# Splitting the next head's weights at the end of a head step instead of in its middle

## The chip, the cores and the metric

The kernel runs on one core of a Trainium2 chip. The metric is the device time of one execution in microseconds. The core's engines work side by side and meet through semaphores: PE (TensorE, matrix products and transposes), ACT (ScalarE), DVE (VectorE), POOL (GpSimd) and SP (SyncE, here the queue that issues DMAs). Each engine takes its own instructions in the order in which they are written.

## The reference

A two-layer decoder on 64 sequences of 64 tokens with 256 features, in float32. The change lies in the first attention, a linear attention with a decay and a gate, 16 heads of 128 channels:

```python
q = hidden_states @ Wq ; k = hidden_states @ Wk ; v = hidden_states @ Wv
beta = sigmoid(hidden_states @ Wb + bb)
gate = silu(hidden_states @ Wg)
q = layernorm(silu(causal_dwconv(q, qconv_w, qconv_b)).reshape(B, L, H, DK), qn_w, qn_b)
k = layernorm(silu(causal_dwconv(k, kconv_w, kconv_b)).reshape(B, L, H, DK), kn_w, kn_b)
# per time step and head:
S = (1 - b) * S + b * (v[:, None] * k[None, :]) ; o = S @ q
x = x + (o * gate) @ Wo            # x entered through a layernorm
```

Behind it stand a recurrence over the context, a mixture of 8 experts, and a second layer with windowed attention, cross attention and a feed-forward part. None of these is touched.

## The kernel before

The function `linear_attention` holds the first attention. The 4096 tokens form 8 blocks of 512, and within a block the 16 heads follow each other, so there are 128 head steps and two that lead in. `run_steps` calls `step(a)` once for each on every engine, in groups of four heads; `a.index(d)` is the number of the head that lies d steps ahead (negative: behind). I number the steps from -2 to 127. One step works on several heads at once: it projects and convolves head n+2, normalises head n+1, forms scores and outputs of head n, and projects the output of head n-1. `a.p` and `a.q` are the two parities by which buffers alternate.

Each weight and each activation is kept as a sum of two parts of the type fp32r, a high and a low one, and a product takes three passes, high by high, high by low and low by high (`split_product`, L411). The weights come from memory whole, once, in the first block (`a.opening`). There ACT copies them to the high part (`high_part`, L543), POOL subtracts that from the original (`low_part`, L292), and SP stores both parts; the other seven blocks load them ready. The buffers `wqk`, `wg`, `wo` and `wv` hold the parts; `raw_qk`, `raw_g`, `raw_o` and `raw_v` the whole weights. In step n the q/k weights of head n+3, the gate weights of head n+1, the output weights of head n and, in every second step, the value weights of a pair of heads are split. So q/k splits stand in steps -2 to 12. `split_here(d)` says whether the head d steps ahead still lies in the first block.

The PE part of a step: PQ and PK (q and k of head n+2 as channels by tokens), the gate into X, the values into X, the output projection into Y, the scores, the transposes of q (`forward` into TQ, `back` into PQ), the weighted sum, and the transposes of k (`forward` into TK, `back` into PK). On ACT, `front` copies PQ and PK to `cq` and `ck`, `conv_sigmoid` makes `tq` and `tk`, `normalise` makes `nq` and `nk` from TQ and TK (L596), and `leave` makes `hq` and `hk` from PQ and PK (L602). DVE adds the other taps of the convolution and takes the statistics. POOL multiplies for silu (L341), forms the beta rows `dm` (L319) and the inverse deviations (`hrs` L328, `hnb` L331).

PQ and PK serve twice: for the products of the new head and for the transposes of an older one. So the first product of a step waits for `leave` of the step before and for its weights:

```python
def proj(a, i):
    if a.has(0): pe.wait_ge(s_hat, a.index(0) * 2 + 1 + i)
    if i == 0: arrived(a, 2, ..., qk_lo, a.index(3), qk_in[p])   # first block: the low part
```

The order of the work is what is written in each engine's `step`.

Of the kernel before, what the change touches and what calls it, by code (L numbers as in the profile page):

```python
# [81 lines left out]
def linear_attention(nc, new_sem, x_sb, ident, x_in, w_qk, w_v, w_g, w_o, w_taps, w_beta, b_beta, ln_cols, qk_parts, g_parts, o_parts, v_parts, decays):  # L82
# [4 lines left out]
    with ExitStack() as ctx:  # L87
# [181 lines left out]
        @block.gpsimd  # L269
        def _(pool):  # L270
            made = 0

            def done(ins):
                nonlocal made
                ins.then_inc(masks, 1)
                made += 1
                pool.wait_ge(masks, made)

            def select(view, base, pattern):
                done(nc.gpsimd.affine_select(out=view, in_=view, compare_op=ALU.not_equal, fill=1.0, base=base, pattern=pattern,  # L280
                                             channel_multiplier=1))

            done(nc.gpsimd.memset(ident, 0.0))
            select(ident, 0, [[-1, P]])
            done(nc.gpsimd.memset(neghalf[:], -0.5))
            done(nc.gpsimd.memset(diag[:], 0.0))
            select(diag[:], 0, [[0, BT], [-1, SEQ]])
            select(diag[:], -SEQ, [[0, BT], [-1, SEQ]])

            def low_part(w, raw, high, low, m):  # L290
                pool.wait_ge(high, m + 1)
                nc.gpsimd.tensor_tensor(out=w[:, 1, :], in0=raw[:], in1=w[:, 0, :].bitcast(F32), op=ALU.subtract).then_inc(low, 1)  # L292

            low_part(wqk[0], raw_qk[0], qk_hi, qk_lo, 0)
            low_part(wv[0], raw_v, v_hi, v_lo, 0)

            def x_rstd(b):
                pool.wait_ge(xvar, b + 1)
                tiles = slice(b * BT, (b + 1) * BT)
                nc.gpsimd.tensor_tensor(out=rs[:, tiles], in0=ve[:, tiles], in1=neghalf[:, 0:BT], op=ALU.pow).then_inc(xrstd, 1)  # L300

            def x_low(b):
                pool.wait_ge(xhi, b + 1)
                s = slice(b * BLK, (b + 1) * BLK)
                nc.gpsimd.tensor_tensor(out=x_lo[:, :, s], in0=xw[b % 2], in1=x_hi[:, :, s].bitcast(F32), op=ALU.subtract).then_inc(xlo, 1)

            x_rstd(0)
            for b in range(BLOCKS):
                if b + 1 < BLOCKS:
                    x_rstd(b + 1)  # L310
                x_low(b)
            pool.wait_ge(zset, BLOCKS)

            def rows_of_beta(a):
                m, q = a.index(1), a.q
                if a.has(-1):
                    pool.wait_ge(s_em, a.index(0))
                tiles = bass.ds(a.block(1) * BT, BT)
                nc.gpsimd.tensor_tensor(out=dm[q][:], in0=diag[:], in1=beta[:, tiles, bass.ds(a.head(1), 1)].to_broadcast([P, BT, SEQ]),  # L319
                                        op=ALU.mult).then_inc(s_dm, 1)  # L320

            def rstd(m, q):
                pool.wait_ge(s_hstat, 8 * m + 8)
                nc.gpsimd.tensor_tensor(out=hm[q][:, 3, :], in0=hst[q][:, :, 1], in1=hst[q][:, :, 4], op=ALU.add).then_inc(s_hsum, 1)
                pool.wait_ge(s_hsum, m + 1)
                nc.gpsimd.tensor_tensor(out=hm[q][:, 4, :], in0=hm[q][:, 3, :], in1=neghalf[:], op=ALU.mult).then_inc(s_hmean, 1)
                pool.wait_ge(s_hvar, m + 1)
                nc.gpsimd.tensor_tensor(out=hrs[q][:], in0=hve[q][:], in1=neghalf[:], op=ALU.pow).then_inc(s_hrstd, 1)  # L328
                pool.wait_ge(s_hmean, m + 1)
                pool.wait_ge(s_hrstd, m + 1)  # L330
                nc.gpsimd.tensor_tensor(out=hnb[q][:], in0=hm[q][:, 4, :], in1=hrs[q][:], op=ALU.mult).then_inc(s_hnb, 1)  # L331

            def out_low(m, q):
                pool.wait_ge(og_hi, m + 1)
                nc.gpsimd.tensor_tensor(out=og_parts[q][:, 1, :], in0=og[q][:], in1=og_parts[q][:, 0, :].bitcast(F32),  # L335
                                        op=ALU.subtract).then_inc(og_lo, 1)

            def silu(m, p):
                for i in range(2):
                    pool.wait_ge(s_sig, 2 * m + 1 + i)  # L340
                    nc.gpsimd.tensor_tensor(out=t[i][p][:], in0=c[i][p][:], in1=t[i][p][:], op=ALU.mult).then_inc(s_silu, 1)  # L341

            def step(a):
                if a.has(1):
                    rows_of_beta(a)
                    rstd(a.index(1), a.q)
                if a.has(-1):
                    out_low(a.index(-1), a.q)
                if a.has(3) and a.split_here(3):
                    low_part(wqk[a.q], raw_qk[a.q], qk_hi, qk_lo, a.index(3))  # L350
                if a.has(2):
                    silu(a.index(2), a.p)
                if a.has(1) and a.split_here(1):
                    low_part(wg[a.q], raw_g[a.q], g_hi, g_lo, a.index(1))
                if a.has(0) and a.opening:
                    low_part(wo[a.p], raw_o, o_hi, o_lo, a.index(0))
                if a.p == 0 and a.split_here(4):
                    low_part(wv[a.r // 2], raw_v, v_hi, v_lo, a.pair(4))

            run_steps(pool, step)  # L360
            n = BLOCKS * H0 - 1
            out_low(n, n % 2)
# [176 lines left out]
        def _(act):  # L539

            def high_part(w, raw, landed, count, high):
                act.wait_ge(landed, count)
                nc.scalar.activation(w[:, 0, :], raw[:], ACT.Copy).then_inc(high, 1)  # L543
# [42 lines left out]
            def conv_sigmoid(a, i):  # L586
                m, p = a.index(2), a.p
                act.wait_ge(s_conv, m * 6 + 3 + 3 * i)
                nc.scalar.activation(t[i][p][:], c[i][p][:], ACT.Sigmoid).then_inc(s_sig, 1)  # L589
# [21 lines left out]
            def step(a):  # L611
                n, p, q = a.n, a.p, a.q
                if a.has(2):
                    front(a, 0)
                if a.has(-1):
                    out_high(a.index(-1), q, a.has(-3), a.index(-2))
                if a.has(2):
                    front(a, 1)
                if a.has(3) and a.split_here(3):
                    if a.has(1):  # L620
                        act.wait_ge(s_qk, a.index(2) * 2)
                        act.wait_ge(qk_kept[q], a.pair(3) * 16)
                    high_part(wqk[q], raw_qk[q], raw_qk_in[q], (a.pair(3) + 1) * 16, qk_hi)
                if a.has(1) and a.split_here(1):
                    if a.has(-1):
                        act.wait_ge(s_g, a.index(0))
                        act.wait_ge(g_kept[q], a.pair(1) * 16)
                    high_part(wg[q], raw_g[q], raw_g_in[q], (a.pair(1) + 1) * 16, g_hi)
                if a.has(1):
                    normalise(a, 0)  # L630
                if a.has(2):
                    conv_sigmoid(a, 0)
                    act.wait_ge(s_v, a.index(3))
                    of = (a.r // 2 + 1) % 2
                    nc.scalar.activation(vs[of][:, 2 * p:2 * p + 2, :], XB.rearrange("p (j n) -> p j n", j=2), ACT.Copy).then_inc(s_vc, 1)
                if a.has(0):
                    act.wait_ge(s_g, a.index(1))
                    nc.scalar.activation(tg[p][:], XA, ACT.Sigmoid).then_inc(s_tg, 1)
                if a.has(2):
                    conv_sigmoid(a, 1)  # L640
                if a.has(0) and a.opening:
                    if a.has(-2):
                        act.wait_ge(s_y, a.index(-1))
                        act.wait_ge(o_kept[p], a.pair(0) * 16)
                    high_part(wo[p], raw_o, raw_o_in, a.index(1) * 16, o_hi)
                if p == 0 and a.split_here(4):
                    to = a.r // 2
                    if a.has(0):
                        act.wait_ge(s_v, a.index(2))
                        act.wait_ge(v_kept[to], (a.quad + (a.r // 2) + (1 - to)) * 16)  # L650
                    high_part(wv[to], raw_v, raw_v_in, (a.pair(4) + 1) * 16, v_hi)
                if a.has(1):
                    normalise(a, 1)
                    leave(a, 0)
                    leave(a, 1)

            run_steps(act, step)
            n = BLOCKS * H0 - 1
# [1776 lines left out]
```

## Time and profile before

| | us |
|---|---|
| median of three runs (3262.07 to 3266.35) | 3263.92 |
| the profiled execution | 3266.35 |
| its span on the core | 3264.6 |
| PE busy in the span | 2844.9 (87%) |
| DVE busy | 2640.3 (81%) |
| POOL busy | 2138.2 (65%) |
| ACT busy | 1875.3 (57%) |

The span is the time from the first to the last instruction in the trace; the execution has 1.75 us around it. Busy shares are means over stages that differ. Slices of the span show where the stages lie:

```profile
## 2 busy tenths in 40 slices
PE   6999999999999999996783999457888888888878
POOL 5986666666666666663667000288989899888880
PEclk9999999999999999998885999668999999999999
```

Each slice is 81.6 us, and a digit is the busy share in tenths. The first attention fills slices 1 to 18. Its first block, with the splits, lies in slices 1 to 3 (53 to 254 us), and POOL's digits 9 and 8 there stand out from the 6 of the later blocks. PEclk is the clock granted to PE in tenths of 2.4 GHz.

### The profile page before, as it was taken

Reading aid. Unit: us, or ns where it says so; the run is one execution under the profiler, and the core shown is the slowest. Engines: PE = TensorE matmul, PEld = TensorE weight load, DVE = VectorE, ACT = ScalarE, POOL = GpSimd, SP = SyncE. Lnnn points to the kernel's source line nnn. Section 1 sums busy time; section 2 is a strip of 40 time slices with the busy share of each in tenths; the row PEclk is TensorE's granted clock in tenths of the full one; section 3 lists DMA queues with packets and bytes.
Section 4 is the critical chain, followed back from the end, with each engine's and each line's share of the span. In section 5 each row is a group of like instructions: output and inputs, shape, how many; then the busy total and the mean of one; then the engine's idle time right before and its main releaser. Section 6 shows DMA issues by size and latency. Waiting matters only on the chain. (4 is left out here: it accounts for less than half of the span.)

```text
span 3264.6 us, 68652 instructions
## 1 busy us (share of the span) xinstructions
PE 2844.9 (87%) x21864; PEld 2295.6 (70%) x21864; DVE 2640.3 (81%) x5789; ACT 1875.3 (57%) x4021; POOL 2138.2 (65%) x2618
## 2 busy tenths in 40 slices
PE   6999999999999999996783999457888888888878
PEld 3888888888888888884442677345666666666667
DVE  6888888888888888883766666378999999999973
ACT  5888778787877787772332333234444444444432
POOL 5986666666666666663667000288989899888880
PEclk9999999999999999998885999668999999999999
DMA  4555444444444444434122222200000000000000
GB/s 141 184 190 161 139 133 141 137 135 142 140 138 134 142 132 152 133 105 160 59 78 81 75 77 72 102 14 17 20 21 17 25 18 22 21 22 20 11 9 11
DMA packets 178643, 288.03 MB, mean 88 GB/s; under 512 B 42256, under 2 KB 103833, under 8 KB 177708
## 3 DMA queue, kind: packets, MB, share of 16 engines
q1 hardware_dynamic: 172206, 267.46, 25.4%
q0 software_dynamic: 6144, 16.79, 1.6%
q8 instruction: 170, 2.79, 0.4%
q14 instruction: 123, 1.00, 0.1%
HBM read 221.99 MB, written 53.78 MB: 84 GB/s over the span
## 5 line engine op out<-in xcount | busy, mean ns | idle before, releaser
L1735 POOL TENSOR_TENSOR l_prod<-l_sco,l_kv 128x256 f32<-128x256 f32 x512 | 442.3, 904 | 87.4 <-DVE l_sco L2238 87.4
L1728 POOL TENSOR_TENSOR l_prod<-l_q,l_kv 128x256 f32<-128x256 f32 x512 | 363.8, 748 | 8.9 <-DVE l_att L2246 6.1
L717 DVE SCALAR_TENSOR_TENSOR a_cq<-a_PQ,a_taps,a_cq 128x504 f32<-128x504 f32 (+2 forms) x384 | 281.9, 734 | 77.2 <-ACT a_cq L583 68.1
L717 DVE SCALAR_TENSOR_TENSOR a_ck<-a_PK,a_taps,a_ck 128x504 f32<-128x504 f32 (+2 forms) x384 | 280.8, 731 | 10.3 <-ACT a_ck L583 1.1
L341 POOL TENSOR_TENSOR a_tq<-a_cq,a_tq 128x512 f32<-128x512 f32 x128 | 166.1, 1298 | 133.6 <-ACT a_tq L589 133.5
L328 POOL TENSOR_TENSOR a_hrs<-a_hve,a_neghalf 128x8 f32<-128x8 f32 x128 | 209.7, 1638 | 25.7 <-DVE a_hve L734 25.1
L484 PE MATMUL a_Y<-a_wo,a_og_parts 128*128 128x256 f32 x1536 | 205.9, 284 | 5.0 <-POOL a_og_parts L335 5.0
L411 PEld LDWEIGHTS a_X<-a_wv,a_xb 128*128 128x128 f32 x1536 | 199.9, 188 | 12.1 <-issue 1.2
L411 PE MATMUL a_PQ<-a_x_hi,a_wqk 128*128 (+1 forms) x512 | 197.8, 427 | 12.1 <-issue 11.4
L411 PE MATMUL a_X<-a_wv,a_xb 128*128 128x256 f32 x1536 | 204.2, 282 | 0.8 <-DMA a_xb<-a_x_lo 0.8
L341 POOL TENSOR_TENSOR a_tk<-a_ck,a_tk 128x512 f32<-128x512 f32 x128 | 163.2, 1275 | 63.3 <-ACT a_tk L589 63.3
L484 PEld LDWEIGHTS a_Y<-a_wo,a_og_parts 128*128 128x128 f32 x1536 | 194.6, 192 | 6.0 <-issue 5.9
L596 ACT ACTIVATE a_nq<-a_TQ,a_hnb,a_hrs 128x128 f32<-128x128 f32 x512 | 192.5, 463 | 1.5 <-POOL a_hnb L331 1.0
L596 ACT ACTIVATE a_nk<-a_TK,a_hnb,a_hrs 128x128 f32<-128x128 f32 x512 | 191.6, 458 | 0.0
L602 ACT ACTIVATE a_hk<-a_PK,a_lncol 128x512 f32<-128x512 f32 x128 | 99.9, 781 | 154.8 <-PE a_PK L503 154.8
L411 PE MATMUL a_X<-a_x_hi,a_wg 128*128 (+1 forms) x512 | 184.0, 400 | 2.3 <-DVE a_og L742 2.3
L411 PE MATMUL a_PK<-a_x_hi,a_wqk 128*128 (+1 forms) x512 | 185.1, 402 | 0.0
L335 POOL TENSOR_TENSOR a_og_parts<-a_og,a_og_parts 128x512 fp32r<-128x512 f32 x128 | 166.4, 1300 | 22.2 <-ACT a_og_parts L609 22.2
L1690 POOL MEMSET l_neghalf<- 128x2 f32 x1 | 0.1, 100 | 253.9 <-POOLq L2325 253.9
L2246 DVE TENSOR_REDUCE l_att<-l_prod 128x64 f32<-128x1024 f32 x128 | 150.3, 1208 | 12.7 <-POOL l_prod L1735 12.6
L583 ACT ACTIVATE a_cq<-a_PQ,a_taps 128x512 f32<-128x512 f32 x128 | 99.9, 780 | 104.1 <-PE a_PQ L411 104.1
L771 DVE TENSOR_TENSOR_SCAN a_em<-a_dr,a_dm 128x256 f32<-128x256 f32 x128 | 158.9, 1241 | 0.0
(400 smaller groups left out, 8549.0 us busy)
## 6 DMA issues: line engine op xcount, KB each, us to landing
a_wqk<-qk_parts SPq DMA_DIRECT2D x112, 512.0 KB, 3.3
a_wv<-v_parts SPq DMA_DIRECT2D x56, 512.0 KB, 3.7
a_wg<-g_parts SPq DMA_DIRECT2D x112, 256.0 KB, 3.3
a_wo<-o_parts SPq DMA_DIRECT2D x112, 256.0 KB, 2.9
a_dr<-decays SPq DMA_DIRECT2D x256, 64.0 KB, 2.6
m_hs<-sorted_rows SPq DMA_DIRECT2D x72, 128.0 KB, 2.0
sorted_outs<-m_ys SPq DMA_DIRECT2D x72, 128.0 KB, 1.7
qk_parts<-a_wqk SPq DMA_DIRECT2D x16, 512.0 KB, 3.1
```

What stands on the lines that cost most here:

```text
L328: nc.gpsimd.tensor_tensor(out=hrs[q][:], in0=hve[q][:], in1=neghalf[:], op=ALU.pow).then_inc(s_hrstd, 1)
L335: nc.gpsimd.tensor_tensor(out=og_parts[q][:, 1, :], in0=og[q][:], in1=og_parts[q][:, 0, :].bitcast(F32), op=ALU.subtract).then_inc(og_lo, 1)
L341: nc.gpsimd.tensor_tensor(out=t[i][p][:], in0=c[i][p][:], in1=t[i][p][:], op=ALU.mult).then_inc(s_silu, 1)
L411: last = nc.tensor.matmul(out, lhs(i, k), rhs(j, k), start=at_pass == PASSES[0], stop=at_pass == PASSES[-1])
L484: last = nc.tensor.matmul(Y[:, j, :], og_parts[p][:, i, j * P:(j + 1) * P], wo[p][:, w, :], start=first and j % 2 == 0 and k == 0, stop=Tr ...
L583: nc.scalar.activation(c[i][p][:], PB[i][:], ACT.Identity, bias=taps[p][:, bias:bias + 1], scale=taps[p][:, tap + KW - 1:tap + KW]).then_i ...
L596: nc.scalar.activation(nrm[i][q][:, j, :], TB[i][:, j, :], ACT.Identity, bias=hnb[q][:, k:k + 1], scale=hrs[q][:, k:k + 1]).then_inc(s_nor ...
L717: nc.vector.scalar_tensor_tensor(out=acc, in0=src, scalar=taps[p][:, tap + k:tap + k + 1], in1=acc, op0=ALU.mult, op1=ALU.add).then_inc(s_ ...
L771: nc.vector.tensor_tensor_scan(out=flat(em[q]), data0=flat(dr[q]), data1=flat(dm[q]), initial=0.0, op0=ALU.mult, op1=ALU.add).then_inc(s_e ...
L1728: nc.gpsimd.tensor_tensor(out=prod[:, h], in0=qv[:, h:h + 1, :].to_broadcast([P, H, HD]), in1=kk, op=ALU.mult).then_inc(S("E_pqk"), 1)
L1735: nc.gpsimd.tensor_tensor(out=prod[:, h], in0=sco[:, h:h + 1, :].to_broadcast([P, HD, H]), in1=vv, op=ALU.mult).then_inc(S("E_pav"), 1)
L2246: nc.vector.reduce_sum(att[:].rearrange("p (h d) -> p h d", d=HD)[:, 4 * k:4 * k + 4, :], prod[:, 4 * k:4 * k + 4], axis=AX).then_inc(S("E ...
```

## The change

On ACT the two copies to the high parts of the q/k and gate weights go from behind `front(a, 1)` to the end of the step. `normalise(a, 1)` and both `leave` go ahead of all four high parts. On POOL the low part of the q/k weights goes behind `silu`. All else, each wait included, stays. In the blocks after the first, no split is made and the order is what it was.

```diff
@@ -346,10 +346,10 @@
                     rstd(a.index(1), a.q)
                 if a.has(-1):
                     out_low(a.index(-1), a.q)
+                if a.has(2):
+                    silu(a.index(2), a.p)
                 if a.has(3) and a.split_here(3):
                     low_part(wqk[a.q], raw_qk[a.q], qk_hi, qk_lo, a.index(3))
-                if a.has(2):
-                    silu(a.index(2), a.p)
                 if a.has(1) and a.split_here(1):
                     low_part(wg[a.q], raw_g[a.q], g_hi, g_lo, a.index(1))
                 if a.has(0) and a.opening:
@@ -616,16 +616,6 @@
                     out_high(a.index(-1), q, a.has(-3), a.index(-2))
                 if a.has(2):
                     front(a, 1)
-                if a.has(3) and a.split_here(3):
-                    if a.has(1):
-                        act.wait_ge(s_qk, a.index(2) * 2)
-                        act.wait_ge(qk_kept[q], a.pair(3) * 16)
-                    high_part(wqk[q], raw_qk[q], raw_qk_in[q], (a.pair(3) + 1) * 16, qk_hi)
-                if a.has(1) and a.split_here(1):
-                    if a.has(-1):
-                        act.wait_ge(s_g, a.index(0))
-                        act.wait_ge(g_kept[q], a.pair(1) * 16)
-                    high_part(wg[q], raw_g[q], raw_g_in[q], (a.pair(1) + 1) * 16, g_hi)
                 if a.has(1):
                     normalise(a, 0)
                 if a.has(2):
@@ -638,6 +628,20 @@
                     nc.scalar.activation(tg[p][:], XA, ACT.Sigmoid).then_inc(s_tg, 1)
                 if a.has(2):
                     conv_sigmoid(a, 1)
+                if a.has(1):
+                    normalise(a, 1)
+                    leave(a, 0)
+                    leave(a, 1)
+                if a.has(3) and a.split_here(3):
+                    if a.has(1):
+                        act.wait_ge(s_qk, a.index(2) * 2)
+                        act.wait_ge(qk_kept[q], a.pair(3) * 16)
+                    high_part(wqk[q], raw_qk[q], raw_qk_in[q], (a.pair(3) + 1) * 16, qk_hi)
+                if a.has(1) and a.split_here(1):
+                    if a.has(-1):
+                        act.wait_ge(s_g, a.index(0))
+                        act.wait_ge(g_kept[q], a.pair(1) * 16)
+                    high_part(wg[q], raw_g[q], raw_g_in[q], (a.pair(1) + 1) * 16, g_hi)
                 if a.has(0) and a.opening:
                     if a.has(-2):
                         act.wait_ge(s_y, a.index(-1))
@@ -649,10 +653,6 @@
                         act.wait_ge(s_v, a.index(2))
                         act.wait_ge(v_kept[to], (a.quad + (a.r // 2) + (1 - to)) * 16)
                     high_part(wv[to], raw_v, raw_v_in, (a.pair(4) + 1) * 16, v_hi)
-                if a.has(1):
-                    normalise(a, 1)
-                    leave(a, 0)
-                    leave(a, 1)
 
             run_steps(act, step)
             n = BLOCKS * H0 - 1
```

Step 2, with all four splits, on ACT before, from the copy of PK to the first `leave` (`a_t..` are the sigmoids, `a_n..` the normalised heads, `a_h..` what `leave` makes):

```order
L583 ACTIVATE a_ck<-a_PK,a_taps 128x512
L543 ACTIVATE a_wqk<-a_raw_qk 128x512
L543 ACTIVATE a_wg<-a_raw_g 128x256
L596 ACTIVATE a_nq<-a_TQ,a_hnb,a_hrs 128x128 x4
L589 ACTIVATE a_tq<-a_cq 128x512
L635 ACTIVATE a_vs<-a_X 128x512
L638 ACTIVATE a_tg<-a_X 128x512
L589 ACTIVATE a_tk<-a_ck 128x512
L543 ACTIVATE a_wo<-a_raw_o 128x256
L543 ACTIVATE a_wv<-a_raw_v 128x512
L596 ACTIVATE a_nk<-a_TK,a_hnb,a_hrs 128x128 x4
L602 ACTIVATE a_hq<-a_PQ,a_lncol 128x512
```

And after the change, from the first instruction behind the copy of PK:

```order
L596 ACTIVATE a_nq<-a_TQ,a_hnb,a_hrs 128x128 x4
L589 ACTIVATE a_tq<-a_cq 128x512
L625 ACTIVATE a_vs<-a_X 128x512
L628 ACTIVATE a_tg<-a_X 128x512
L589 ACTIVATE a_tk<-a_ck 128x512
L596 ACTIVATE a_nk<-a_TK,a_hnb,a_hrs 128x128 x4
L602 ACTIVATE a_hq<-a_PQ,a_lncol 128x512
L602 ACTIVATE a_hk<-a_PK,a_lncol 128x512
L543 ACTIVATE a_wqk<-a_raw_qk 128x512
L543 ACTIVATE a_wg<-a_raw_g 128x256
L543 ACTIVATE a_wo<-a_raw_o 128x256
L543 ACTIVATE a_wv<-a_raw_v 128x512
```

The high parts of wqk and wg have moved from ahead of `nq` to behind `hk`, and those of wo and wv from ahead of `nk` to behind them.

POOL in the same step before, from the low part of the output projection's input:

```order
L335 TENSOR_TENSOR a_og_parts<-a_og,a_og_parts 128x512
L292 TENSOR_TENSOR a_wqk<-a_raw_qk,a_wqk 128x512
L341 TENSOR_TENSOR a_tq<-a_cq,a_tq 128x512
L341 TENSOR_TENSOR a_tk<-a_ck,a_tk 128x512
L292 TENSOR_TENSOR a_wg<-a_raw_g,a_wg 128x256
L292 TENSOR_TENSOR a_wo<-a_raw_o,a_wo 128x256
L292 TENSOR_TENSOR a_wv<-a_raw_v,a_wv 128x512
L319 TENSOR_TENSOR a_dm<-a_diag,a_beta 128x256
```

And after:

```order
L335 TENSOR_TENSOR a_og_parts<-a_og,a_og_parts 128x512
L341 TENSOR_TENSOR a_tq<-a_cq,a_tq 128x512
L341 TENSOR_TENSOR a_tk<-a_ck,a_tk 128x512
L292 TENSOR_TENSOR a_wqk<-a_raw_qk,a_wqk 128x512
L292 TENSOR_TENSOR a_wg<-a_raw_g,a_wg 128x256
L292 TENSOR_TENSOR a_wo<-a_raw_o,a_wo 128x256
L292 TENSOR_TENSOR a_wv<-a_raw_v,a_wv 128x512
L319 TENSOR_TENSOR a_dm<-a_diag,a_beta 128x256
```

The low part of wqk has moved from ahead of the two silu products to behind them; it is still ahead of the other low parts.

## Rows read from the trace of the kernel before

**Rows 1.** Busy time by stretch: us, PE PEld DVE ACT POOL busy, PEclk, DMA share, GB/s.

```profile
110.00:121.00 11.00, 10.72 (x91) 9.37 (x90) 9.94 (x22) 9.50 (x21) 10.50 (x13) 1.00 0.70 228
414.00:427.00 13.00, 13.00 (x116) 11.35 (x114) 11.03 (x27) 9.65 (x19) 8.29 (x10) 1.00 0.31 94
781.00:786.00 5.00, 4.73 (x11) 3.76 (x12) 1.67 (x4) 1.30 (x2) 2.25 (x4) 0.50 0.46 163
```

**Rows 2.** Timeline of PE, first matmul of steps 0, 5, 13, 14: start us, us, engine.

```profile
75.79 0.78 PE L411 MATMUL a_PQ<-a_x_hi,a_wqk 128*128 128x512 f32 x1
132.66 0.48 PE L411 MATMUL a_PQ<-a_x_hi,a_wqk 128*128 128x512 f32 x1
222.37 0.48 PE L411 MATMUL a_PQ<-a_x_hi,a_wqk 128*128 128x512 f32 x1
233.12 0.48 PE L411 MATMUL a_PQ<-a_x_hi,a_wqk 128*128 128x512 f32 x1
```

**Rows 3.** Timeline of all engines: handoffs in step 0, two copies in step 4, its end.

```profile
80.24 0.62 ACT L543 ACTIVATE a_wqk<-a_raw_qk 128x512 fp32r<-128x512 f32 x1
80.94 1.29 POOL L292 TENSOR_TENSOR a_wqk<-a_raw_qk,a_wqk 128x512 fp32r<-128x512 f32 x1 [1.93 <-ACT a_wqk L543]
83.16 1.27 POOL L341 TENSOR_TENSOR a_tq<-a_cq,a_tq 128x512 f32<-128x512 f32 x1 [0.93 <-ACT a_tq L589]
84.58 0.63 PE L494 MATMUL a_TQ<-ident,a_tq 128*128 128x128 f32 x4 [0.27 <-POOL a_tq L341]
...
123.07 0.78 ACT L583 ACTIVATE a_cq<-a_PQ,a_taps 128x512 f32<-128x512 f32 x1 [0.62 <-PE a_PQ L411]
123.75 0.62 ACT L609 ACTIVATE a_og_parts<-a_og 128x512 fp32r<-128x512 f32 x1
132.31 0.60 PE L503 MATMUL a_PK<-ident,a_nk 128*128 128x128 f32 x4
132.95 0.78 ACT L602 ACTIVATE a_hk<-a_PK,a_lncol 128x512 f32<-128x512 f32 x1 [0.58 <-PE a_PK L503]
```

**Rows 4.** Timeline of PE at block boundaries and at the end of the stage.

```profile
429.10 0.79 PE L411 MATMUL a_PQ<-a_x_hi,a_wqk 128*128 x1 [2.09 <-issue]
441.32 0.48 PE L411 MATMUL a_PQ<-a_x_hi,a_wqk 128*128 x1
452.17 0.48 PE L411 MATMUL a_PQ<-a_x_hi,a_wqk 128*128 x1
...
781.27 0.79 PE L411 MATMUL a_PQ<-a_x_hi,a_wqk 128*128 x1 [2.28 <-issue]
794.77 0.48 PE L411 MATMUL a_PQ<-a_x_hi,a_wqk 128*128 x1
...
1464.09 0.50 PE L411 MATMUL a_X<-a_x_hi,a_wg 128*128 128x512 f32 x1 [1.87 <-DVE a_og L742]
1474.19 1.66 PE L484 MATMUL a_Y<-a_wo,a_og_parts 128*128 128x256 f32 x12 [0.95 <-POOL a_og_parts L335]
1480.98 2.90 PE L484 MATMUL a_Y<-a_wo,a_og_parts 128*128 128x256 f32 x12 [2.89 <-POOL a_og_parts L335]
```

**Rows 5.** POOL's wg and wo (ns min/median/max); dm, hnb, nq in step 5; step -1.

```profile
L292 POOL TENSOR_TENSOR a_wg<-a_raw_g,a_wg x16: 734/1114/1122, 74.0 to 242.1; 128x256 fp32r<-128x256 f32 x16
L292 POOL TENSOR_TENSOR a_wo<-a_raw_o,a_wo x16: 722/726/1114, 87.0 to 252.8; 128x256 fp32r<-128x256 f32 x16
...
133.79 0.63 POOL L319 TENSOR_TENSOR a_dm<-a_diag,a_beta 128x256 f32<-128x256 f32 x1
136.75 0.21 POOL L331 TENSOR_TENSOR a_hnb<-a_hm,a_hrs 128x8 f32<-128x8 f32 x1
137.55 1.50 ACT L596 ACTIVATE a_nq<-a_TQ,a_hnb,a_hrs 128x128 f32<-128x128 f32 x4
...
72.97 0.63 PE L494 MATMUL a_TQ<-ident,a_tq 128*128 128x128 f32 x4 [3.73 <-POOL a_tq L341]
```

**Rows 6.** DMA issues: KB each, median us from issue to landing.

```profile
a_raw_qk<-in_w_qk_dram SPq DMA_DIRECT2D x16, 256.0 KB, 4.3
```

## The prediction

> **Forecast: slower, about 3335 us, some 71 us (2.2%) above the median of before.**
>
> **What bounds the kernel now.** I read the busy time by stretch first, because the change touches only the sixteen heads of the first block. In that stretch PE is busy 10.72 of 11.00 us and POOL 10.50; in an undisturbed stretch of a later block PE is busy all 13.00 of 13.00 us and POOL 8.29 [rows 1]. So PE bounds both, and in the first block POOL, which also makes the low parts of the weights, stands close behind it. Next I read the timeline of PE for the first matmul of PQ, which opens each step. Step 0 opens at 75.79 us and step 13 at 222.37: 146.6 us for thirteen steps, 11.28 each [rows 2]. Step 13, which no longer splits q/k weights, takes 233.12 - 222.37 = 10.75. So all that splitting costs only about 0.5 us a step today: it lies beside PE work. Last I read the end of one step in the timeline of all engines, since that is where the change puts the work [rows 3].
>
> **What is moved.** Nothing is added or removed. On ACT the high parts of wqk (0.62 us [rows 3]) and of the half as wide wg leave the middle of the step, and with those of wo and wv they now stand behind nk, hq and hk, the last copies of the step. On POOL the low part of wqk goes behind the two silu products. PE keeps its order. Its next instruction after the transposes into PK is the first matmul of the next step's PQ, and that waits for the low part of the very wqk that this step splits. There are two wqk buffers and the split is for the next head, so there is no spare step in which to be late. The waits of each instruction are the same as before; what changes is what they are queued behind: the high part behind hk, which itself waits for PE's last transposes, and PE's next step behind the low part. The chain is closed, and PE stands still in it.
>
> **Term 1, the tail.** At the end of step 4 PE's transposes into PK run from 132.31 to 132.91, and hk starts at 132.95: 0.04 [rows 3]. An ACT copy from PSUM of 0.78 frees the next one after 123.75 - 123.07 = 0.68. The high part lasts 0.62. From its end to POOL's start, where POOL stood waiting for it, is 80.94 - 80.86 = 0.08. The low part lasts 1.29. From POOL's end to PE's matmul, where PE stood waiting, is 84.58 - 84.43 = 0.15. So PE restarts 0.04 + 0.68 + 0.62 + 0.08 + 1.29 + 0.15 = 2.86 us after its last transpose, at 135.77, where before it started step 5 at 132.66 (overlapping the last transposes) [rows 2]: 3.11 us late. Nothing covers it: PE has no other instruction ahead of that matmul in its order. The low parts of wg, wo and wv stand behind that of wqk on POOL, but are wanted only 3 us or more into the next step. The raw weights land 4.3 us after their issue [rows 6], and that issue is nearly a whole step ahead of the split, so no DMA becomes late; SP's queue meets only semaphores that are due by then.
>
> **Term 2, the clock.** A PE that stands still for 2.86 us does not come back at full speed, as this trace shows at the block boundaries, where the same body of work follows a pause for another reason. Each of the five boundaries has such a pause; the rows show those of 2.09 and 2.28 us, and the other three lie near them. In each the clock falls, in one of the five a little after the restart. The first matmul takes 0.79 us instead of 0.48 [rows 4], and over 781 to 786 the granted clock is 0.50, that is 1.2 GHz; ahead of a boundary it is 1.00, 2.4 GHz [rows 1]. The step behind such a pause takes 12.22 us in two of the five (429.10 to 441.32) and 13.50 in three (781.27 to 794.77) [rows 4]. Mean: (2 x 12.22 + 3 x 13.50) / 5 = 12.99, against 10.85 for the one after it (441.32 to 452.17). A pause of 2.89 us at 1480.98 shows the same: twelve 256-column matmuls take 2.90 us, where they took 1.66 shortly before [rows 4]. A pause of 1.87 us at 1464.09 left the clock up: the first matmul takes 0.50 [rows 4]. Ours is about as long as the longest of these that let it fall, so I take the fall for every step: 12.99. Ends: 12.22 and 13.50.
>
> The Trainium skill (TensorE: Matmul & The Clock Gate, the section on HAM oscillation) tells of a kernel whose waits between short bursts made the clock fall in every burst; the same page (the section on the HAM clock gate) lets the point of each change depend on a phase that runs free of the kernel. By the rows every pause of our length falls; by that phase some could be spared, and the sum would then lie between the forecast and the first rival below.
>
> **Does the body get shorter?** ACT is rid of the conversions ahead of nq and of nk, and POOL of 1.29 us ahead of silu. That is the gain of the change, but PE's body can fall only to the 10.75 to 10.85 us of an unsplit step, and the 12.99 is already built on such a body. So it is in the term.
>
> **Sum for steps 0 to 12.** Each becomes 12.99 + 3.11 = 16.10; thirteen make 209.3 against 146.6: +62.7.
>
> **The edges.** Step 0 itself starts later by the tail of the step before it, +3.1. The tail of the very first step delays its successor by under 1 us, which is absorbed, as PE waits 3.73 us there for POOL anyway [rows 5]. Step 13 has no tail of wqk, but starts behind one: 12.99 - 10.75 = +2.2. After steps 13, 14 and 15 the low parts of wg and wo (1.11 and 0.73) come behind hk and so ahead of POOL's chain for the normalisation, which lasts 136.96 - 133.79 = 3.2 us from dm to hnb [rows 5]. POOL can begin them about 1.1 us after PE's last transpose (0.04 and 0.68 of hk, then wg's high part, at most 0.4 as half of 0.62 and its start), which puts hnb some 5.7 us into the next step. ACT starts nq 137.55 - 132.66 = 4.9 us into a step now, behind two high parts [rows 2, 5], so without them at about 3.8. Part of that delay shows: I estimate 1.25 us each after steps 13 and 14 and 0.5 after 15, where only wo is left, +3.0. From nothing to twice that is possible. Total: 62.7 + 3.1 + 2.2 + 3.0 = **+71.0 us**. The profiled run took 3266.35 us (span 3264.6 and 1.75 around it), so its counterpart is 3337.4; against the median 3263.92 it is 3334.9. I predict **3335 us**. With the ends of the clock term (12.22 or 13.50 for fourteen steps) the sum is 71.0 - 14 x 0.77 = +60 or 71.0 + 14 x 0.51 = +78, and a longer pause than any at the boundaries may cost a little more: 3322 to 3346 for this case.
>
> **Rivals.**
> 1. *The clock holds.* Then POOL's backlog shows instead: behind the low part of wqk stand wg 1.11, wo 0.73 and, in every second step, wv 1.29, then dm to hnb 3.2. With wv, which is as wide as wqk, hnb ends 1.11 + 0.73 + 1.29 + 3.2 - 0.15 = 6.2 us into the step; with the shortest wg, 0.73 [rows 5], it is 5.8. Without wv it is 4.5 to 4.9, as today. So in every second step ACT starts nq about 1 us later than its 4.9 of today, and with it the end of the body. Body 11.0 us (between 11.28 and 10.75) for seven steps and 11.28 + 1.0 = 12.3 for six, each with the tail: 7 x 14.11 + 6 x 15.41 = 191.2, less 146.6 is +44.6, with the edges 3.1 + 3.0 about +51: 3315 us. If half of the pauses let the clock fall, +60. For it: no pause in the middle of a block has been this long, and the boundaries have a loop's branch in them. Against: five of five, and the pause at 1480.98 has none. Chance of holding wholly or in part 0.18.
> 2. *The clock holds and POOL keeps up*, the body falls to 10.75: 13 x 13.86 = 180.2, +33.6 and 3.1: about 3300 us. Against: the sum of POOL's rows above. 0.03.
> 3. *The clock stays down through the first block.* PE's 10.75 us at half speed are at most 21.5, so 13 x 24.6 = 320, +173: up to 3437 us. Against: the steps behind the boundaries are over in 12.22 and 13.50 us [rows 4], so the clock came back in them, over one unbroken PE stretch as here. 0.03.
> 4. *Faster.* The relief of ACT and POOL in mid-step takes the step from 11.28 to 10.75 and the splits are in time after all: -0.53 x 13 = -7 us, 3257 us. It decides only if the low part of wqk is ready before PE's last transpose, that is if the high part could run at least 2 us before hk; in the new order it stands behind it. 0.02.
> 5. *The change is not felt* (splits of block one outside what the order of the program sets): 3264 us. Against: the instruction order of ACT and POOL is changed in exactly these steps. 0.02.
>
> **Numbers.** The forecast case has 0.72. The range 3306 to 3350 holds its whole spread and nearly all of rival 1; it leaves out rivals 2 to 5 and a longer cold stretch than the rows show. This kernel can be told from no change at about 0.2%, 6.5 us. Faster 0.02, same 0.02, slower 0.96.
>
> **What would show it.** In the changed profile steps 0 to 13 should open about 16 us apart, with a PE pause of 2.8 to 2.9 us before the first PQ matmul, put down to POOL wqk, and POOL's wqk put down to ACT wqk straight after hk. The granted clock should read about 0.8 over the first block, and 0.5 in the first 3 to 6 us of a step. ACT should stand longer ahead of cq. From step 17 on everything should lie later by a constant. If the pause is there and the PQ matmuls last 0.40, rival 1 holds: steps then alternate between 14.1 and 15.4 us. If the steps open 11 us apart, the chain is not closed as I read it and the forecast is wrong at its root.

## The result and the profile after

The changed kernel takes 3324.2 us (median of 4 runs, 3323.2 to 3331.0) against 3265.1 for the kernel before (4 runs): a ratio of 1.0185, 95% interval 1.0168 to 1.0203, that is +60 us. The profiled execution took 3310.5 us, less than all timed ones; below, a second profile of the same kernel shows a first block about as costly, and a difference that lies in later stages.

The page of the changed kernel, its first part (span, then busy time, share and instructions of each engine):

```profile
span 3308.7 us, 68652 instructions
PE 2858.6 (86%) x21864; PEld 2306.8 (70%) x21864; DVE 2638.5 (80%) x5789; ACT 1876.1 (57%) x4021; POOL 2128.4 (64%) x2618
```

And of its second part the clock in 40 slices:

```profile
PEclk8989999999999999998897899668999999999989
```

Same instructions, much the same busy times. What is new shows in PE's waits from step 0 to step 13 (79 to 278 us; in total, times, longest):

```profile
PE a_PQ L411 <- POOL a_wqk L292: 38.7, 14, 2.8
PE a_Y L484 <- POOL a_og_parts L335: 3.2, 3, 1.1
PE a_X L464 <- ACT a_vs L625: 0.7, 1, 0.7
```

Fourteen pauses before the first product of a step make up 38.7 us. The wait for POOL's wqk is new. Before the change the longest entry for these steps was:

```profile
PE a_TQ L494 <- POOL a_tq L341: 2.0, 9, 0.3
```

The timeline of all engines at the end of step 1 has the chain of the forecast (start us, us, engine):

```profile
106.87 0.60 PE L503 MATMUL a_PK<-ident,a_nk 128*128 128x128 f32 x4
...
107.51 0.78 ACT L602 ACTIVATE a_hk<-a_PK,a_lncol 128x512 f32<-128x512 f32 x1 [1.28 <-PE a_PK L503]
...
108.19 0.62 ACT L543 ACTIVATE a_wqk<-a_raw_qk 128x512 fp32r<-128x512 f32 x1
...
108.88 1.26 POOL L292 TENSOR_TENSOR a_wqk<-a_raw_qk,a_wqk 128x512 fp32r<-128x512 f32 x1 [3.52 <-ACT a_wqk L543]
...
110.29 0.47 PE L411 MATMUL a_PQ<-a_x_hi,a_wqk 128*128 128x512 f32 x1 [2.82 <-POOL a_wqk L292]
```

PE ends its transposes at 107.47 and starts again at 110.29, as late as it takes ACT and POOL, one after the other, to do hk and the two parts of wqk. That answers to [rows 3]. The next view is what answers to [rows 2] and to the clock rows of [rows 1]: busy time over steps 1, 2, 5, 6, 9 and 13, from one opening to the next (us of PE, PEld, DVE, ACT, POOL, then PEclk, DMA share, GB/s):

```profile
95.02:110.29 15.27, 12.45 (x91) 10.66 (x91) 9.33 (x22) 9.67 (x20) 10.45 (x13) 0.89 0.48 165
110.29:124.10 13.81, 10.99 (x91) 9.55 (x91) 9.56 (x22) 10.08 (x21) 9.23 (x12) 1.00 0.40 124
...
154.57:169.60 15.03, 11.24 (x91) 9.59 (x91) 9.56 (x22) 9.56 (x20) 10.46 (x13) 1.00 0.50 168
169.60:184.89 15.29, 12.56 (x90) 10.69 (x91) 9.31 (x22) 10.19 (x21) 9.21 (x12) 0.89 0.36 113
...
215.21:231.65 16.44, 13.71 (x90) 11.57 (x90) 9.40 (x22) 9.67 (x20) 10.43 (x13) 0.81 0.45 152
...
277.28:288.02 10.74, 10.74 (x91) 9.52 (x91) 7.63 (x14) 7.66 (x16) 7.83 (x10) 1.00 0.68 235
```

Four kinds of step are seen: 13.8 us where the clock held and no wv was split before, 15.0 to 15.1 where it held behind a wv split, 15.1 to 15.5 where it fell, and one of 16.4 where it stayed low for longer. Steps 0 to 12 take 277.28 - 79.50 = 197.8 us, against 146.6: +51.2. The clock held in steps 2, 5, 7, 11 and 13, so it was low after nine of fourteen pauses, though all lasted 2.73 to 2.82 us. One of the nine is step 0, which opened at the slow clock before the change too (0.78 us for its first product, [rows 2]).

Behind a wv split the backlog of POOL shows, but at another place than I had named. Step 5, with the clock up (timeline of all engines):

```profile
155.86 1.30 POOL L292 TENSOR_TENSOR a_wv<-a_raw_v,a_wv 128x512 fp32r<-128x512 f32 x1
...
159.93 0.20 POOL L331 TENSOR_TENSOR a_hnb<-a_hm,a_hrs 128x8 f32<-128x8 f32 x1
...
160.09 1.27 POOL L335 TENSOR_TENSOR a_og_parts<-a_og,a_og_parts 128x512 fp32r<-128x512 f32 x1
...
160.17 1.50 ACT L596 ACTIVATE a_nq<-a_TQ,a_hnb,a_hrs 128x128 f32<-128x128 f32 x4 [1.72 <-POOL a_hnb L331]
...
161.51 1.66 PE L484 MATMUL a_Y<-a_wo,a_og_parts 128*128 128x256 f32 x12 [1.06 <-POOL a_og_parts L335]
```

hnb starts 5.4 us into the step (4.1 at [rows 5]), nq starts 0.7 us later in its step than there, and PE is stopped by neither: it stops 1.06 us at the output projection, for the low part of og, which stands behind hnb on POOL. In step 14 it is the same with 1.39 us:

```profile
293.68 0.20 POOL L331 TENSOR_TENSOR a_hnb<-a_hm,a_hrs 128x8 f32<-128x8 f32 x1
...
295.25 1.67 PE L484 MATMUL a_Y<-a_wo,a_og_parts 128*128 128x256 f32 x12 [1.39 <-POOL a_og_parts L335]
```

Steps 14 and 15 take 12.36 and 12.35 us instead of 10.75, steps 16 and 17 lose 0.9 and 0.2. From step 18 on the changed kernel is 59.2 us behind, and stays so up to the boundary after step 31. After that the profile gives some back: at step 112 it is 51.9 us behind, at the end 44.1. The timeline of PE at the first boundary shows how (compare [rows 4]):

```profile
488.69 0.49 PE L411 MATMUL a_PQ<-a_x_hi,a_wqk 128*128 x1 [2.47 <-issue]
...
499.44 0.48 PE L411 MATMUL a_PQ<-a_x_hi,a_wqk 128*128 x1
```

The pause is as long as before, but the clock held and the step took 10.75 us, not 12.22. None of the five boundary steps is longer here than 12.32.

### The profile page after: what moved, and what is told of

The parts are those of the page before. It is cut to its first block and busy times, and to the rows that moved or that the text cites. A ratio compares the mean times of both kernels' runs of the same rounds, so it can differ in the third digit from the quotient of the medians.

```text
span 3308.7 us, 68652 instructions
## 1 busy us (share of the span) xinstructions
PE 2858.6 (86%) x21864; PEld 2306.8 (70%) x21864; DVE 2638.5 (80%) x5789; ACT 1876.1 (57%) x4021; POOL 2128.4 (64%) x2618
## 5 line engine op out<-in xcount | busy, mean ns | idle before, releaser
L1728 POOL TENSOR_TENSOR l_prod<-l_q,l_kv 128x256 f32<-128x256 f32 x512 | 363.6, 748 | 13.6 <-DVE l_att L2246 12.0
L411 PE MATMUL a_PQ<-a_x_hi,a_wqk 128*128 (+1 forms) x512 | 201.2, 434 | 51.9 <-POOL a_wqk L292 39.3
L411 PEld LDWEIGHTS a_X<-a_wv,a_xb 128*128 128x128 f32 x1536 | 200.0, 188 | 12.1 <-issue 1.2
L484 PEld LDWEIGHTS a_Y<-a_wo,a_og_parts 128*128 128x128 f32 x1536 | 194.5, 192 | 13.7 <-issue 13.6
L771 DVE TENSOR_TENSOR_SCAN a_em<-a_dr,a_dm 128x256 f32<-128x256 f32 x128 | 157.1, 1227 | 0.0
```

The source lines that it names most:

```text
L411: last = nc.tensor.matmul(out, lhs(i, k), rhs(j, k), start=at_pass == PASSES[0], stop=at_pass == PASSES[-1])
L484: last = nc.tensor.matmul(Y[:, j, :], og_parts[p][:, i, j * P:(j + 1) * P], wo[p][:, w, :], start=first and j % 2 == 0 and k == 0, stop=Tr ...
L771: nc.vector.tensor_tensor_scan(out=flat(em[q]), data0=flat(dr[q]), data1=flat(dm[q]), initial=0.0, op0=ALU.mult, op1=ALU.add).then_inc(s_e ...
L1728: nc.gpsimd.tensor_tensor(out=prod[:, h], in0=qv[:, h:h + 1, :].to_broadcast([P, H, HD]), in1=kk, op=ALU.mult).then_inc(S("E_pqk"), 1)
```

## Experiments

All ran against the kernel before. The times are medians, with the ratio to it and its interval. "First block" means the profile: how far the run is behind before at step 20, where all splitting is over.

### after_again: the changed kernel once more

> The changed kernel once more, unaltered. Theory A: its loss is made in steps -1 to 16 of the first block and is the same each time within a few us (+54 to +62 us there), while which pauses let PE's clock fall differs from run to run, so that the later stages shift by some us either way. Expected: about 3324 us, ratio 1.018; PE pause of 2.7 to 2.8 us before the first PQ matmul in steps 0 to 13. Theory B: the profiled execution (3310 us, 14 us below the timed ones) is the typical one and the loss in the first block varies as much as that; then steps 0 to 13 would take other times than 197.8 us by 10 us or more.

3329.5 us, ratio 1.0188 (1.0171 to 1.0205). Steps 0 to 12 take 197.46 us in this profile, against 197.78 in the first; first block +61.7 us. Busy time and clock over steps 2, 4 and 11:

```profile
111.02:126.37 15.35, 12.53 (x90) 10.66 (x91) 9.41 (x22) 10.19 (x21) 9.22 (x12) 0.88 0.33 112
...
141.51:155.31 13.80, 11.07 (x91) 9.59 (x91) 9.57 (x22) 10.08 (x21) 9.23 (x12) 1.00 0.38 126
...
246.50:262.99 16.49, 13.67 (x91) 11.55 (x91) 9.41 (x22) 9.66 (x20) 10.52 (x13) 0.81 0.45 151
```

Step 2 lost the clock here and kept it in the first profile; with step 4 it is the other way round; the long fall is in step 11 instead of 9. In all the clock was low after 11 of the 14 pauses, against 9. So which pauses are hit is not set by the kernel, while the sum over the block came out within 0.3 us for steps 0 to 12 and within 2.5 us for the whole block. At the end this profile is 62.5 us behind. Theory A holds. The first profile's 44 us come from the later stages, where the two profiles of one and the same kernel differ by 16 us. Nearly all of that lies behind step 112, and was not traced.

### wqk_last: only the q/k split at the end

```diff
 # ACT, shortened: high parts of wg, wo, wv as in the kernel before
-    high_part(wqk[q], ...)        # was behind front(a, 1)
     normalise(a, 1); leave(a, 0); leave(a, 1)
+    high_part(wqk[q], ...)
 # POOL, shortened
-    low_part(wqk, ...)            # was ahead of silu
     silu(...); low_part(wg, ...); low_part(wo, ...); low_part(wv, ...)
+    low_part(wqk, ...)
```

> Only the q/k split goes to the end of the step (ACT: high part of wqk behind hk; POOL: its low part behind those of wg, wo and wv). The others stay in mid-step, so nothing stands between the low part of wqk and dm. Theory A (pause, clock and POOL backlog each cost): the pause stays 2.8 us, no backlog; a step takes 13.8 us where the clock holds and 15.2 where it falls, also in the steps behind a wv split, and steps 14 to 16 take 10.75 again: 13 x 13.8 + 9 x 1.4 - 146.6 + 3.7 = +49 us, 3314. Theory B (the backlog costs nothing, it lies under the slow clock): as the changed kernel, +59, 3324.

3324.0 us, ratio 1.0171 (1.0150 to 1.0192); first block +53.6. Busy time and clock over steps 3, 4 and 5:

```profile
129.17:142.87 13.70, 10.97 (x90) 9.52 (x90) 9.51 (x22) 9.56 (x20) 9.55 (x12) 1.00 0.56 183
142.87:158.16 15.29, 12.56 (x90) 10.70 (x90) 9.59 (x22) 10.10 (x21) 10.85 (x13) 0.89 0.36 113
158.16:173.40 15.24, 12.51 (x90) 10.67 (x91) 9.39 (x22) 9.47 (x20) 9.65 (x12) 0.89 0.50 165
```

As theory A has it, the step behind a wv split is 13.7 us where the clock holds, and steps 14 to 16 are back at 10.75. The time does not decide for theory A: 3324 was theory B's number, and the run is only some 5 us shorter than the changed kernel (ratio 1.0171 against 1.0185 and 1.0188, intervals that overlap). The first block lies between the two forecasts (+49 and +59), as steps 0 and 1 had long falls (16.15 and 16.62). Theory B has a part in it: in the changed kernel the backlog does lie under the slow clock wherever both meet (15.27 us with a fall and 15.03 without, behind a wv split). The q/k split alone thus makes nearly the whole loss.

### wqk_last_filled and after_filled: the pause filled with products

`PB[0]` is PQ, which the first real product overwrites. The first run adds these lines to wqk_last, the second to the changed kernel.

```diff
 # shortened
 def proj(a, i):
     if a.has(0): pe.wait_ge(s_hat, ...)
     if i == 0:
+        if a.has(0) and a.split_here(2):
+            for _ in range(12):
+                nc.tensor.matmul(PB[0][:], x_hi[:, 0, 0:P], x_hi[:, 0, 0:BLK], start=True, stop=True)
         arrived(a, 2, ...)
```

> As wqk_last, and PE runs twelve extra matmuls of 512 columns (12 x 0.235 = 2.8 us) into PQ between the copy hq and the wait for the low part, in steps 0 to 13; their result is overwritten. Theory A: they fill the pause and add nothing to it, the clock stays at 1.00 through the first block, and each step takes 13.8 us: 13 x 13.8 - 146.6 + 3.1 = +36 us, 3301. Theory B (the clock falls for another reason than the pause, or costs nothing on the path): no less than wqk_last.

3310.8 us, ratio 1.0128 (1.0111 to 1.0145); first block +41.3. Steps -1, 2 and 3:

```profile
66.75:84.33 17.58, 14.21 (x52) 12.13 (x53) 8.07 (x22) 8.25 (x17) 8.32 (x11) 0.64 0.29 99
...
111.82:125.64 13.82, 13.81 (x102) 11.70 (x103) 9.81 (x22) 10.08 (x21) 10.92 (x13) 1.00 0.39 125
125.64:139.41 13.77, 13.77 (x102) 11.70 (x102) 9.49 (x22) 9.57 (x20) 9.66 (x12) 1.00 0.56 182
```

The clock reads 1.00 in every step from 0 to 13, and each takes 13.71 to 13.84 us, 179.25 for thirteen: +32.7, where +32.8 was expected. The rest of the loss stands ahead of it: step -1 took 17.58 us at a clock of 0.64, on top of the later start of that step, and step 0 opens 8.5 us late instead of 3.1. Ahead of step 0 the twelve extra products ran in part at the slow clock and took 4.04 us instead of 3.0. They ended after the low part was ready, at 84.33 against 83.51 us, so there they cost some time themselves.

> The changed kernel with the same twelve extra matmuls in the pause. Theory A: the clock stays up; steps behind a wv split take 15.05 us (POOL's backlog), the others 13.8: 6 x 15.05 + 7 x 13.8 - 146.6 = +40.3, step 0 starts 3.1 later, steps 14 to 16 lose 4.3: +48 us, 3313. Theory B (the clock costs nothing here, as the backlog is as long): 3324.

3318.4 us, ratio 1.0156 (1.0139 to 1.0173); first block +48.4. Steps 3 and 4:

```profile
121.85:136.91 15.06, 14.01 (x102) 11.75 (x102) 9.56 (x22) 9.57 (x20) 10.46 (x13) 1.00 0.49 167
136.91:150.74 13.83, 13.81 (x103) 11.74 (x103) 9.56 (x22) 10.09 (x21) 9.24 (x12) 1.00 0.39 125
```

The two lengths alternate as forecast. Thirteen steps take 186.4 us. So the extra work on PE did not leave the changed kernel as it was, as theory B wants it, but shortened these steps by 11.4 us. The times agree: taken together, the changed kernel ran at 3329.5 us (lowest 3324.8) and after_filled at 3318.4 (highest 3322.5), wqk_last at 3324.0 (lowest 3317.3) and wqk_last_filled at 3310.8 (highest 3311.9). Theory B falls in both.

### wqk_before_hk: the high part one place earlier

```diff
 # ACT, shortened
-    normalise(a, 1); leave(a, 0); leave(a, 1); high_part(wqk[q], ...)
+    normalise(a, 1); leave(a, 0); high_part(wqk[q], ...); leave(a, 1)
```

> The changed kernel, with the high part of wqk one place earlier on ACT, between hq and hk. It then runs under PE's transposes into PK and does not wait for them. Theory A: PE's pause falls from 2.8 to about 1.4 us, too short for the clock to fall (a pause of 1.87 held it), and steps take 12.4 us, or 13.6 behind a wv split: 7 x 12.4 + 6 x 13.6 - 146.6 + 1.7 + 4.3 = +28 us, 3293. Theory B (the clock falls in pauses of 1.4 us too): about +40, 3305.

3294.4 us, ratio 1.0079 (1.0064 to 1.0095); first block +28.7. PE's waits from step 0 to 13 (total, times, longest):

```profile
PE a_Y L484 <- POOL a_og_parts L335: 9.6, 11, 1.6
PE a_PQ L411 <- POOL a_wqk L292: 8.1, 10, 1.2
PE a_PQ L411 <- ACT a_hk L602: 3.5, 4, 0.9
```

Busy time and clock over steps 3 and 4:

```profile
116.31:129.86 13.55, 11.23 (x91) 9.58 (x91) 9.58 (x22) 10.05 (x22) 10.50 (x12) 1.00 0.54 185
129.86:142.20 12.34, 11.22 (x90) 9.58 (x90) 9.61 (x23) 9.56 (x22) 9.26 (x11) 1.00 0.44 141
```

One instruction moved by one place is worth about half of the loss or more (28.7 us instead of 59.2 and 61.7 in the first block, ratio 1.0079 instead of 1.0185). The pause ahead of PQ is at most 1.2 us, and the clock stays at 1.00 in steps 1 to 13, also behind the stops of up to 1.6 us at the output projection. The steps take 12.34 and, with small deviations, 13.6, as expected, but not all of it stands where it was expected: the pause is mostly 0.8 to 0.9 us instead of 1.4, and PE loses the rest at the output projection, waiting for the low part of og.

### pool_only and wo_wv_last: the rest of the change by itself

In the first, ACT is as before and only POOL has silu ahead of the low part of wqk. In the second, only the high parts of wo and wv go behind hk, and POOL is as before.

> ACT as before; only on POOL the low part of wqk goes behind the silu products. Theory A: POOL now stands idle while ACT makes nq and tq (about 2.1 us from hnb to tq, of which og's low part fills 1.3), and the chain hnb, nq, tq, silu q, silu k, the low parts, dm, hnb closes on itself: 11.0 us, or 12.3 with wv, a mean of 11.7 against 11.28: +6 us, 3271. Theory B: silu starts 0.2 us earlier behind wv steps and PE's waits of 0.3 us for it go: -3 us.

3276.4 us, ratio 1.0027 (1.0016 to 1.0037), about +9. Busy time and clock over steps 5 and 6:

```profile
140.86:153.08 12.22, 11.50 (x94) 9.51 (x92) 11.25 (x24) 9.47 (x20) 10.68 (x13) 1.00 0.62 206
153.08:164.60 11.52, 11.03 (x91) 9.50 (x91) 10.19 (x22) 9.99 (x21) 9.77 (x12) 1.00 0.48 148
```

And PE's largest wait from step 0 to 13:

```profile
PE a_X L411 <- DVE a_og L742: 4.3, 6, 0.9
```

Slower, on the side of theory A, with a mean of 12.0 us a step over steps 0 to 12 where 11.7 was expected. The relief that the reorder was to bring to silu is not to be seen: silu waits for ACT's tq, POOL stands idle ahead of it, as theory A has it, and in step 6 it starts 6.9 us into the step, where it started at 6.7 before the change (150.55 - 143.89). The first line is from step 6, the others from step 7:

```profile
159.99 1.28 POOL L341 TENSOR_TENSOR a_tq<-a_cq,a_tq 128x512 f32<-128x512 f32 x1 [1.32 <-ACT a_tq L589]
...
165.72 1.31 POOL L292 TENSOR_TENSOR a_wv<-a_raw_v,a_wv 128x512 fp32r<-128x512 f32 x1
...
165.90 1.15 DVE L732 SCALAR_TENSOR_TENSOR a_hm<-a_hm 128x8 f32<-128x8 f32 x1
```

But PE's largest wait is none of that chain: behind a wv split it waits for DVE's og. In step 7 one of DVE's small instructions ahead of og, beside POOL's low part of wv, takes 1.15 us, where it took 0.17 in step 7 before, and og starts 3.0 us into the step instead of 2.1. So the sign and nearly the size came out, and the path of the loss only in part.

> Only the high parts of wo and wv go behind hk on ACT, wqk and wg stay in mid-step, POOL as before. Theory A: no PE pause before PQ and no fall of the clock, but POOL's low parts of wo and wv start only 1.1 us after PE's last transpose, so dm and hnb come up to 1.8 us later and out_proj or forward wait: about +17 us, 3282. Theory B: nk and hq start earlier and PE's waits of 0.3 us for nk go, POOL has room: -3 us.

3289.2 us, ratio 1.0069 (1.0056 to 1.0083), about +22. PE's largest wait from step 0 to 13:

```profile
PE a_Y L484 <- POOL a_og_parts L335: 13.8, 11, 1.9
```

Busy time and clock over steps 1, 2 and 3:

```profile
87.37:100.53 13.16, 11.01 (x94) 9.57 (x92) 9.61 (x23) 10.07 (x21) 10.76 (x12) 1.00 0.55 191
100.53:112.44 11.91, 11.00 (x93) 9.56 (x92) 9.61 (x23) 9.68 (x20) 9.52 (x11) 1.00 0.47 146
112.44:126.81 14.37, 12.44 (x94) 10.90 (x92) 9.21 (x23) 10.07 (x21) 10.37 (x12) 0.88 0.51 174
```

Theory A in its place and nearly in size (+17 expected). It missed that a clock fall is in it: PE stops 1.9 us at the output projection in each step behind a wv split; in steps 3, 7 and 11 the clock falls after it, in 1, 5 and 9 it holds. None of the three parts tried alone (the q/k split, POOL's order, the high parts of wo and wv) gives a gain, and no version pointed to one that beats the kernel before, whose steps are only some 0.5 us over unsplit ones (146.6 / 13 = 11.28 us against 10.75).

## Why the prediction was right, and where it was not

**What was right.** The kernel became slower, mainly for the reason given: 3324 us lies in the range of 3306 to 3350, 11 us under the forecast of 3335. The chain PE, hk, high part, low part, PE is closed in each of steps -1 to 12. The pause of 2.86 us, added up from [rows 3], measured 2.73 to 2.82. The body beside it came to 13.8 - 3.1 = 10.7 us, the unsplit step of [rows 2].

**The clock term was too large.** It stood at 12.99 us for the body of every step, from the five boundaries of [rows 4]. Measured, the clock held after 5 of 14 pauses, and where it was low the body was 12.0 to 12.4 us in most, 13.3 in one; over steps 0 to 12 the mean body, backlog included, was 197.8 / 13 - 3.1 = 12.1. So the step that failed is "I take the fall for every step", and with it the mean of 12.99. The five boundaries of one trace were a small sample. Over the nine profiles of this study the 45 boundary steps came out at 10.8 us twelve times, near 12.2 twenty-one times and near 13.5 twelve times: a mean of 12.2. The case that the clock holds in part, which stands under the first rival, came nearest to what happened, and its +60 for half of the falls is what the runs gave, partly by luck, as the next point shows.

**Terms overlap.** For steps 0 to 12 the profiles separate them. The first row of the table to add something holds two edits (the q/k split at the end, and the extra products), and its +32.7 is the pause less what the body became shorter; each row after it is one edit away from a neighbour.

| | us | adds |
|---|---|---|
| before | 146.6 | |
| pause, clock held, no backlog (wqk_last_filled) | 179.3 | +32.7 |
| with POOL's backlog (after_filled) | 186.4 | +7.1 |
| with the clock (the changed kernel) | 197.8 | +11.4 |
| pause and clock without the backlog (wqk_last) | 194.8 | |

The clock adds 15.5 us without the backlog and 11.4 with it, as both delay the same instructions: behind a wv split a fall costs 0.2 us (15.27 against 15.03), elsewhere about 1.5. Each of these sums is one profile, so a few us of the difference may be which pauses were hit. In the forecast the backlog was in the rival without a clock fall, and the clock in the case without backlog; both happened, by turns. I had +62.7 for these steps; they gave +51.2.

**The edges.** Step 0 opened 3.7 us late (3.1 forecast). Step 13 lost nothing (2.2 forecast), as the clock held there. Steps 14 to 17 lost 4.3 (3.0 forecast); the backlog came as worked out, hnb starting 5.7 us into step 14, but PE waited for the low part of og behind it, not for nq. Sum: 51.2 + 3.7 + 4.3 = 59.2.

**The other rivals.** POOL did not keep up, so 3300 us was out of reach; where it was made to keep up and the clock held (wqk_last_filled), the thirteen steps took 179.3 us, close to the 180.2 worked out for that rival. The clock came back in every step. A faster kernel would have needed the low part before PE's last transpose; even in wqk_before_hk it came 0.75 us after PE's last transposes (at the end of step 3, 129.80 against 129.05).

**Which pauses are hit.** Over the three profiles with this pause and nothing in it (two of the changed kernel, one of wqk_last) the clock was low after 29 of 42 pauses, in other steps each time. The Trainium skill (TensorE: Matmul & The Clock Gate, the section on the HAM clock gate) says that where the clock changes depends on a phase that runs free of the kernel. The traces agree with that, though none shows the phase itself, and I had given it too little weight.

## What to carry to other kernels

Work that is moved to the end of an engine's step is cheap only if nobody waits for it at the start of the next; look for the instruction that reads its result, and count the handoffs of that chain from the rows, for here their sum came out to within 0.13 us. When ACT holds the chain, ask which copy must come first: one place earlier, ahead of an instruction that waits for PE, saved about half of the loss. A pause of PE costs its length and, with some chance, a slow stretch after it, so price that by its frequency, and do not add it to another wait that lies over the same instructions.

## What the runs showed of the hardware

- After a PE pause of 2.7 to 2.8 us the granted clock was low in 9 of 14 cases in the first profile and in 29 of 42 over three, after one of 1.9 us in three of six in wo_wv_last, and after the stops of at most 1.6 us in steps 1 to 13 of wqk_before_hk in none. Equal pauses differ in outcome. Where no backlog lay over it, the cost came in steps: none, about 1.5 us, about 2.7 us.
- Twelve useless products of 512 columns, put into the pause, saved 11.4 us in the profiled steps, and 11.1 us over the kernel in the runs taken together (3318.4 against 3329.5 us); against the first measurement (ratio 1.0156 instead of 1.0185) the intervals overlap at the edge.
- The low part of wg took 1.11 us in the kernel before and 0.73 in the changed one, for the same 128x256 operation. In the former it ran beside DVE's scan (a two-input operation, L771); in the latter it came later, in step 6 while DVE stood idle. The scan itself took 1.45 us beside it and 1.10 without it. The low part of wqk took 1.66 instead of 1.27 us where pool_only put it beside the scan, and pool_only's slow DVE instruction above is the same the other way round. That the two engines hold each other up is read from what ran at that time, and was not tried by itself.
